# Splitting the first 64 rows of a recommendation tower into two tiles of 32 rows, with ScalarE copies and SyncE's transfers put in another order

## The chip, the cores and the metric

The kernel runs on one core of one Trainium2 chip. The metric is the device time of one execution in microseconds (us). Engines are named as the profile names them: PE is TensorE, DVE is VectorE, ACT is ScalarE, POOL is GpSimd, SP is SyncE, which here only issues DMAs.

## What is computed

512 rows each pick one line of 32 numbers from 32 tables. Two layers of crossed products follow, then a small dense tower.

```python
e = jnp.stack([tbl_0[ids[:, 0]], ..., tbl_31[ids[:, 31]]], axis=1)   # 512 x 32 fields x 32 dims
# twice, with filters W of (1, 32*m, 128):
z = jnp.einsum('bhd,bmd->bhmd', x0, prev)
cur = relu(jnp.einsum('bpd,pn->bnd', z.reshape(b, h * m, d), W[0]))
# the sum over d of both layers' cur, joined with dense_ctx:
h = jnp.maximum(h @ W_top1 + b_top1, 0.0)
h = jnp.maximum(h @ W_top2 + b_top2, 0.0)
y = h @ W_top3
```

## The kernel before

The 512 x 32 pairs of row and dimension are cut into 32 strips of 512 columns. A strip is 64 rows times 8 dimensions, so four strips (`PER_TILE`) belong to one row tile of 64 rows (`ROWS`). POOL gathers a row tile with 16 indirect DMAs (`gather`, L246 to L251): the 128 partitions hold 64 rows twice (`FOLD` = 2), once for fields 0 to 15 and once for 16 to 31. `EARLY` = 32 gathers, two tiles, stand ahead of all other work of POOL, and two more ahead of each later pair of blocks.

From the gathered tile PE turns x (`turn_x`), ACT copies it from PSUM (`copy_x`), and SP stores it to the scratch tensor `x_rows` in DRAM (`store_x`), where 16 fields are repeated behind the 32. Loads then bring each strip back in shifted forms: four DMAs `x_four`, four of 256 KB `x_shift` (`load_near`) and three of 64 KB `x_shift` (the far ones, L315). `load_shift` issues all eleven for one strip. For strip 0 ACT's own queue issues `x_four` and the far ones (L475, L479).

Layer 1 of strip a: ACT copies `x_four` to the PSUM bank `ps_four` (`copy_four`), DVE multiplies it with `x_shift` (`product`, z), PE sums into `ps0` (`layer1`), and ACT and DVE split the result in a high and a low part (`take_cur0`). Layer 2 is cut into 16 units a strip: for each, PE runs three matmuls into one of two banks `act_sums`, which ACT scales (`scale_quad`, L415, factors `xs`), and three into one of four banks `vec_sums`, which DVE chains onto `cur` (`chain_quads`, L587). POOL adds ACT's products of eight units to `part` (`add_pair`), with which DVE's chain of these eight begins. `xs` is a copy of the gathered tile in another layout (`take_xs`: four copies a tile, L400).

Every engine's instructions stand in a written order. After a prologue come steps a = -1 to 31 of 16 slots each. In step a the units of strip a run, ACT's being 10 to 13 units ahead (`LEAD`), and layer 1 of strip a + 2 runs between them, so that step -1 holds ACT's units 0 to 9 and layer 1 of strip 1, and DVE's units begin with step 0. In slot 11 (`FOUR_SLOT`) of step a ACT does `copy_four(a + 3)`; in step -1 that is strip 2. It waits for `four_in`, the landing of strip 2's `x_four`. The 13 loads of the dense tower's weights and inputs (`top_in`, L342 to L349), used at the end only, stand on SP's queue ahead of the first store.

Of the kernel before, what the change touches and what calls it, by code (L numbers as in the profile page):

```python
# [25 lines left out]

# [16 lines left out]
ROWS = 64  # L43
FOLD = P // ROWS
JOINED = FIELDS // FOLD
COLS = 512
DIMS = COLS // ROWS
BLOCKS = COLS // P
PER_TILE = DIM // DIMS
# [26 lines left out]
TURN_SLOT = 3  # L76
EARLY_TURN_SLOT = 2
# [7 lines left out]

def build_cin_tower(nc: bass.Bass, dense_t, ids, bases, table, w_top1, b_top1, w_top2, b_top2, w_top3,
                    w0_wide, w0_tall, w1, identity, same_row, out):
    TILES = ids.shape[1]
    B = TILES * ROWS
    STRIPS = TILES * PER_TILE  # L90
# [9 lines left out]
    with ExitStack() as ctx:  # L100
# [8 lines left out]

        ids_raw = sb("ids_raw", [P, TILES, JOINED], I32)  # L110
        bases_sb = sb("bases_sb", [P, JOINED], I32)
        ids_sb = sb("ids_sb", [P, TILES, JOINED], I32)
        emb = sb("emb", [P, TILES, JOINED, DIM])
        ident = sb("ident", [P, P])
        same_row_sb = sb("same_row_sb", [P, ROWS])
# [41 lines left out]
        DONE = (TILES - 1) * ROWS  # L157
# [53 lines left out]
        STORE_DMAS = FOLD + 1  # L211
        HALVES = [(f2 * JOINED, f2) for f2 in range(FOLD)] + [(FIELDS, 0)]
# [32 lines left out]
        def _(pool):  # L245
            def gather(n):  # L246
                t, f = n // JOINED, n % JOINED
                nc.gpsimd.indirect_dma_start(  # L248
                    out=emb[:, t, f, :], out_offset=None, in_=table,
                    in_offset=bass.IndirectOffsetOnAxis(ap=ids_sb[:, t, f:f + 1].bitcast(U32), axis=0),  # L250
                ).then_inc(gathered[t], DMA)  # L251
# [20 lines left out]
            for n in range(EARLY):  # L272
                gather(n)
            done, total = EARLY, TILES * JOINED
            for p in range(PAIRS):
                for n in range(done, min(done + GATHERS, total)):
                    gather(n)
                done += GATHERS
                add_pair(p)
# [3 lines left out]
        def _(sp):  # L283
            def store_x(t, first, last, stored, halves):

                strips = x_rows[t * PER_TILE + first:t * PER_TILE + last]
                at = strips[0, 0:1, :]
                for row, f2 in halves:
                    sp.dma_start(bass.AP(at.tensor, at.offset + row * COLS,
                                         [[ROWS, P], [(FIELDS + SHIFTS) * COLS, last - first], [1, ROWS]]),  # L290
                                 xt[:, first:last, f2 * ROWS:(f2 + 1) * ROWS]).then_inc(stored, DMA)
# [10 lines left out]
            def load_shift(a):  # L302
                t, s = a // PER_TILE, a % 2
                sp.wait_ge(x_stored, (t + 1) * STORE_DMAS * DMA)
# [45 lines left out]
            sp.wait_ge(x_copied, 1)  # L350
            store_x(0, 0, 1, first_stored, HALVES[:FOLD])
            sp.wait_ge(x_copied, 2)
            store_x(0, 1, PER_TILE, x_stored, HALVES)
            sp.wait_ge(first_stored, STORE_DMAS * DMA)
            load_near(0)
            sp.wait_ge(shift_in[0], SHIFT_DMAS * DMA)
            load_shift(1)
            for a in range(2, STRIPS):

                turn = turned_in(a - 3)  # L360
                if turn is not None:
                    sp.wait_ge(x_copied, turn + 2)
                    store_x(turn, 0, PER_TILE, x_stored, HALVES)
# [8 lines left out]
        def _(act):  # L372
            def copy_x(t, first=0, last=PER_TILE):
                act.wait_ge(x_turned, t + (2 if last == PER_TILE else 1))
                if t > 0:

                    act.wait_ge(first_stored, STORE_DMAS * DMA)
                    act.wait_ge(x_stored, t * STORE_DMAS * DMA)
# [12 lines left out]
            def take_xs(t, part):  # L391

                d2, f2 = divmod(part, FOLD)
                if part == 0:
                    act.wait_ge(gathered[t], JOINED * DMA)
                    if t >= 2:
                        act.wait_ge(chained, 2 * STTS * PER_TILE * (t - 1))
                        act.wait_ge(act_scaled, 2 * HALF * PER_TILE * (t - 1))
                dims = emb[f2 * ROWS:(f2 + 1) * ROWS, t].rearrange("p f (e two k) -> p f e two k", two=FOLD, k=PER_TILE)
                nc.scalar.copy(xs[d2 * ROWS:(d2 + 1) * ROWS, t % 2, f2 * JOINED:(f2 + 1) * JOINED],  # L400
                               dims[:, :, :, d2, :]).then_inc(xs_ready, 1)

            def scale_quad(j):
# [4 lines left out]
                if j % (2 * HALF * PER_TILE) == 0:  # L408
                    act.wait_ge(xs_ready, XS_PARTS * (c // PER_TILE + 1))
# [49 lines left out]
            for i in range(W1_PARTS):  # L459
                cols = slice(i * PART, (i + 1) * PART)  # L460
                act.wait_ge(w1_in[i], DMA)
                nc.scalar.copy(w1_hi[:, cols], w1_raw[:, cols]).then_inc(w1_high, 1)
            copy_x(0, 0, 1)
            at = x_rows[0, 0:1, :]
            act.wait_ge(x_copied, 1)
            row, f2 = HALVES[FOLD]
            act.dma_start(bass.AP(at.tensor, at.offset + row * COLS, [[ROWS, P], [1, ROWS]]),
                          xt[:, 0, f2 * ROWS:(f2 + 1) * ROWS]).then_inc(first_stored, DMA)
            copy_x(0, 1, PER_TILE)
            for part_of in range(XS_PARTS):  # L470
                take_xs(0, part_of)
            act.wait_ge(first_stored, STORE_DMAS * DMA)
# [4 lines left out]
            for copy in range(FAR_ROWS // FIELDS):  # L477
# [26 lines left out]
        def _(dve):  # L504
# [89 lines left out]
            def step(a):  # L594
                if a >= 0 and a % PER_TILE == 0:
# [226 lines left out]
```

## Time and profile before

| what | value |
|---|---|
| three runs | 891.13, 891.25 (median), 891.40 us |
| profiled execution, its own time | 891.34 us |
| its span, first to last instruction | 889.5 us |
| outside the span | 1.84 us |
| PE busy | 854.1 us, 96% of the span |
| POOL, DVE, ACT busy | 721.7 (81%), 749.0 (84%), 658.0 us (74%) |
| first matmul of layer 2 | starts at 44.61 us |
| first matmul for DVE (step 0) | starts at 57.77 us |

Times in the trace count from the span's start. From 57.8 us to 862 us PE is busy in nearly every microsecond. What is not PE's work lies ahead of that and behind it, so a change in the first 58 us is worth what it moves the 57.77 us, less what PE has to wait in the steps behind.

### The profile page before, as it was taken

How to read it: one execution, taken by the hardware profiler on the slowest of the kernel's cores; microseconds unless marked ns; L12 is line 12 of the kernel's file. 1: busy time of each engine (PE TensorE's matmuls, PEld its weight loads, DVE VectorE, ACT ScalarE, POOL GpSimd, SP SyncE). 2: the span in 40 equal slices, each digit the busy share in tenths (PEclk: the TensorE clock that was granted, in tenths of full speed). 3: DMA queues.
4: the chain of work that ended last, by engine and by line, in shares of the span. 5: the costliest groups of instructions: out<-in, count | busy, mean ns of one | idle time of the engine just before them, and what ended most of it. 6: DMA issues, size and time to landing. Idle time of an engine off the chain costs nothing.

```text
span 889.5 us, 13353 instructions
## 1 busy us (share of the span) xinstructions
PE 854.1 (96%) x3482; PEld 648.2 (73%) x3482; DVE 749.0 (84%) x2296; ACT 658.0 (74%) x2200; POOL 721.7 (81%) x452
## 2 busy tenths in 40 slices
PE   0699999999999999999999999999999999999998
PEld 0267777777777777777777777777777777777874
DVE  0457898898988999888998989888989889899883
ACT  2187778777877788777878778777888778777752
POOL 6779988988888888888888888888887767777770
DMA  8770632016330442206330253305411063300000
GB/s 186 158 160 4 154 74 60 15 23 138 71 72 3 98 96 42 68 4 157 70 72 3 49 111 72 72 4 124 98 41 36 11 143 69 69 1 1 1 1 0
DMA packets 41521, 58.51 MB, mean 66 GB/s; under 512 B 22148, under 2 KB 29668, under 8 KB 37349
## 3 DMA queue, kind: packets, MB, share of 16 engines
q1 hardware_dynamic: 36869, 55.07, 27.1%
q0 software_dynamic: 4096, 2.11, 1.9%
q10 hardware_dynamic: 480, 0.49, 0.2%
q8 instruction: 27, 0.44, 0.2%
q14 instruction: 49, 0.40, 0.2%
HBM read 54.49 MB, written 3.15 MB: 65 GB/s over the span
## 4 chain that ended last, share of the span: by engine, by line
PE 94%; POOL 2%; DMA 1%; ACT 1%; issue 1%; DVE 0%; ACTq 0%; SPq 0%
PE vec_sums L671 13%; PE vec_sums L672 13%; PE vec_sums L673 13%; PE act_sums L671 13%; PE act_sums L673 13%; PE act_sums L672 13%; PE ps L661 12%; POOL emb L248 2%; PE ps L665 1%; PE vec_sums L775 1%; DMA x_shift<-x_rows 1%; ACT scaled L415 0%; PE ps L654 0%; DMA emb<-table,ids_sb 0%; DMA bases_sb<-bases 0%
## 5 line engine op out<-in xcount | busy, mean ns | idle before, releaser
L415 ACT ACTIVATE scaled<-act_sums,xs 128x128 f32<-128x128 f32 x2048 | 585.0, 369 | 170.8 <-PE act_sums L673 170.1
L587 DVE SCALAR_TENSOR_TENSOR cur<-vec_sums,xs,cur 128x128 f32<-128x128 f32 x1920 | 522.7, 341 | 38.3 <-PE vec_sums L673 36.7
L260 POOL TENSOR_TENSOR scaled<-scaled 128x1024 f32<-128x1024 f32 x192 | 461.0, 2401 | 96.1 <-ACT scaled L415 90.5
L671 PE MATMUL vec_sums<-w_lo,cur_hi 128*128 128x512 f32 x512 | 251.2, 491 | 0.3 <-DVE cur L587 0.3
L671 PE MATMUL act_sums<-w_lo,cur_hi 128*128 128x512 f32 x512 | 201.5, 394 | 2.9 <-DVE cur_lo L534 1.5
L672 PE MATMUL vec_sums<-w_hi,cur_hi 128*128 128x512 f32 x512 | 200.3, 391 | 0.0
L673 PE MATMUL vec_sums<-w_hi,cur_lo 128*128 128x512 f32 x512 | 200.1, 391 | 0.0
L673 PE MATMUL act_sums<-w_hi,cur_lo 128*128 128x512 f32 x512 | 199.8, 390 | 0.0
L672 PE MATMUL act_sums<-w_hi,cur_hi 128*128 128x512 f32 x512 | 199.5, 390 | 0.0
L248 POOL DMA_INDIRECT emb<-table,ids_sb x128 | 122.9, 960 | 34.7 <-issue 25.3
L661 PE MATMUL ps<-z,w 128*128 128x512 f32 x256 | 130.4, 592 | 2.0 <-DVE z L521 2.0
L671 PEld LDWEIGHTS vec_sums<-w_lo,cur_hi 128*128 128x128 f32 x512 | 96.3, 188 | 45.8 <-DVE cur L587 16.9
L672 PEld LDWEIGHTS vec_sums<-w_hi,cur_hi 128*128 128x128 f32 x512 | 96.4, 188 | 44.7 <-issue 29.8
L671 PEld LDWEIGHTS act_sums<-w_lo,cur_hi 128*128 128x128 f32 x512 | 96.2, 188 | 27.5 <-ACT scaled L415 4.0
L672 PEld LDWEIGHTS act_sums<-w_hi,cur_hi 128*128 128x128 f32 x512 | 96.1, 188 | 21.4 <-issue 1.0
L673 PEld LDWEIGHTS vec_sums<-w_hi,cur_lo 128*128 128x128 f32 x512 | 96.1, 188 | 21.4
L673 PEld LDWEIGHTS act_sums<-w_hi,cur_lo 128*128 128x128 f32 x512 | 96.1, 188 | 20.0
L263 POOL TENSOR_TENSOR scaled<-scaled 128x512 f32<-128x512 f32 x64 | 90.4, 1413 | 5.0
L521 DVE TENSOR_TENSOR z<-x_shift,ps_four 128x1024 f32<-128x1024 f32 x64 | 77.3, 1207 | 12.2 <-DMA x_shift<-x_rows 7.8
L587 DVE SCALAR_TENSOR_TENSOR cur<-vec_sums,xs,part 128x128 f32<-128x128 f32 x128 | 41.1, 342 | 30.3 <-PE vec_sums L673 29.6
L661 PEld LDWEIGHTS ps<-z,w 128*128 128x128 f32 x256 | 48.2, 189 | 14.7 <-DVE z L521 3.4
L268 POOL TENSOR_TENSOR part<-scaled 128x256 f32<-128x256 f32 x64 | 47.2, 737 | 5.0
(69 smaller groups left out, 310.7 us busy)
## 6 DMA issues: line engine op xcount, KB each, us to landing
x_shift<-x_rows SPq DMA_DIRECT2D x128, 256.0 KB, 5.0
x_four<-x_rows SPq DMA_DIRECT2D x124, 64.0 KB, 2.0
x_shift<-x_rows SPq DMA_DIRECT2D x93, 64.0 KB, 5.2
x_rows<-xt SPq DMA_DIRECT2D x21, 128.0 KB, 2.2
emb<-table,ids_sb POOLq DMA_INDIRECT x128, 2.5
scaled<-w SPq DMA_DIRECT2D x4, 512.0 KB, 6.6
wt<-W_top SPq DMA_DIRECT2D x2, 512.0 KB, 6.0
x_rows<-xt SPq DMA_DIRECT2D x3, 96.0 KB, 2.1
```

What stands on the lines that cost most here:

```text
L248: nc.gpsimd.indirect_dma_start(out=emb[:, t, f, :], out_offset=None, in_=table, in_offset=bass.IndirectOffsetOnAxis(ap=ids_sb[:, t, f:f + ...
L260: nc.gpsimd.tensor_tensor(total, total, halves[:, n], ALU.add).then_inc(part_added, 1)
L263: nc.gpsimd.tensor_tensor(total[:, :, 0:2 * MAPS], total[:, :, 0:2 * MAPS], total[:, :, 2 * MAPS:4 * MAPS], ALU.add).then_inc(part_added, 1)
L268: nc.gpsimd.tensor_tensor(part[:, p % 2], four[:, :, 0], four[:, :, 1], ALU.add).then_inc(part_added, 1)
L415: last = nc.scalar.activation(scaled[:, p % 2, q, e % 2, i * MAPS:(i + 1) * MAPS], act_sums[:, j % ACT_BANKS, i * MAPS:(i + 1) * MAPS], AC ...
L521: nc.vector.tensor_tensor(z[:, tiles], x_shift[:, s, tiles], ps_four[:].unsqueeze(1).to_broadcast([P, ST // 2, COLS]), ALU.mult).then_inc( ...
L587: nc.vector.scalar_tensor_tensor(out=cur1[:, c % 2, e, :], in0=vec_sums[:, unit % VEC_BANKS, i * MAPS:(i + 1) * MAPS], scalar=factor(c, QU ...
L661: nc.tensor.matmul(ps0[:], w0[:, t, :], z[:, 1 + t, :], start=(t == 0), stop=False)
L665: nc.tensor.matmul(ps0[:], w0_far[:], far[:], start=False, stop=True).then_inc(l0_done, 1)
L671: nc.tensor.matmul(bank, hi, w1_lo[:, maps], start=True, stop=False)
L672: nc.tensor.matmul(bank, hi, w1_hi[:, maps], start=False, stop=False)
L673: return nc.tensor.matmul(bank, lo, w1_hi[:, maps], start=False, stop=True)
```

## The change

- Row tiles may differ in size. The first two have 32 rows, each gathered by 8 indirect DMAs (fold 4), with two strips each; tiles of 64 rows as before follow. Strip 0 so needs 8 gathers, not 16. `EARLY` is 24, and the first two pairs are preceded by four gathers each.
- A tile of 32 rows needs 16 small copies for `xs` instead of four. Of tile 0's, 4 stand behind the last quarter of `w1_hi` and 12 behind ACT's DMA issues; of tile 1's, 7 stand behind `copy_four(0)` and 9 in slots 7 to 15 of step 0.
- ACT casts three of four quarters of `w1_hi` ahead of the first `copy_x` and the fourth behind. DVE no longer waits for tile 0's gathers before it makes `w1_lo`.
- SP: strip 0's stores (4, and 2 by ACT), strip 0's near loads, then strip 1's stores, strip 1's loads, and behind these the 13 loads for the dense tower. Tile 1's stores, which strip 2 needs, follow them.
- Tile 1 (strips 2 and 3) is turned in slot 7 of step -1 by PE and copied there by ACT. Before, strip 2 belonged to tile 0.
- Index bases come as 128 x 128 words, not 128 x 16, and ids are added in two parts. `same_row` has a 32-row and a 64-row form; the last pooling turn takes eight tiles instead of seven.

```diff
-ROWS = 64
...
+SMALL, LARGE = 32, 64
+SMALL_TILES = 2
...
+W1_EARLY = 3
+XS_EARLY = 4
+XS_AHEAD = 7
+EARLY = 24
 GATHERS = 2
+CATCH_UP = 2
...
+FIRST_TURN_SLOT = 7
...
+def row_tiles(batch):
+
+    tiles, row, strip, gather = [], 0, 0, 0
+    while row < batch:
+        rows = SMALL if len(tiles) < SMALL_TILES else LARGE
+        fold = P // rows
+        dims = COLS // rows
+        tiles.append(Tile(row, rows, fold, FIELDS // fold, dims, DIM // dims, strip, gather, FIELDS // fold))
+        row, strip, gather = row + rows, strip + DIM // dims, gather + FIELDS // fold
+    return tiles
...
+        turn_steps = {tile.strip - 3: t for t, tile in enumerate(tiles) if t > 0}
+        xs_steps = {tile.strip - 2: t for t, tile in enumerate(tiles) if t > 0}
...
+                more = GATHERS + (2 if p < CATCH_UP else 0)
+                for n in range(done, min(done + more, ALL_GATHERS)):
                     gather(n)
-                done += GATHERS
+                done += more
                 add_pair(p)
...
+            sp.wait_ge(x_copied, 1)
+            store_x(0, 0, 1, first_stored, parts(tiles[0])[:tiles[0].fold])
+            sp.wait_ge(first_stored, FIRST_STORES * DMA)
+            load_near(0)
+            sp.wait_ge(x_copied, 2)
+            store_x(0, 1, tiles[0].strips, x_stored, parts(tiles[0]))
+            sp.wait_ge(shift_in[0], SHIFT_DMAS * DMA)
+            load_shift(1)
             for m in range(M1):
...
-            sp.wait_ge(x_copied, 1)
-            store_x(0, 0, 1, first_stored, HALVES[:FOLD])
-            sp.wait_ge(x_copied, 2)
-            store_x(0, 1, PER_TILE, x_stored, HALVES)
-            sp.wait_ge(first_stored, STORE_DMAS * DMA)
-            load_near(0)
-            sp.wait_ge(shift_in[0], SHIFT_DMAS * DMA)
-            load_shift(1)
...
+                    if a == 0 and XS_AHEAD <= slot < copies[1] - copies[0]:
+                        take_xs(1, slot)
+                    if slot in XS_SLOTS and factors is not None and factors > 1:
+                        take_xs(factors, XS_SLOTS.index(slot))
+                    if slot == (TURN_SLOT if a >= 0 else FIRST_TURN_SLOT) and turn is not None:
+                        copy_x(turn, 0, tiles[turn].strips)
...
-            dve.wait_ge(gathered[0], JOINED * DMA)
```

SP's queue in the prologue, before. `scaled<-w` are the four quarters of the layer-2 filter, `x_rows<-xt` are stores, and rows 15 to 22 are eight loads for the dense tower:

```order
14 L338 DMA scaled<-w 128x8x128 x4
15 L342 DMA ctx_sb<-dense_t 16x512
...
24 L345 DMA wt<-W_top 128x4x256
...
27 L349 DMA bt<-b_top 128x2x1
28 L289 DMA x_rows<-xt 128x64 x2
29 L289 DMA x_rows<-xt 128x3x64 x3
30 L297 DMA x_shift<-x_rows 32x2048 x4
31 L310 DMA x_four<-x_rows 32x512 x4
32 L297 DMA x_shift<-x_rows 32x2048 x4
33 L315 DMA x_shift<-x_rows 32x512 x3
34 L310 DMA x_four<-x_rows 32x512 x4
```

The same place after the change:

```order
14 L380 DMA scaled<-w 128x8x128 x4
15 L331 DMA x_rows<-xt 128x32 x4
16 L339 DMA x_shift<-x_rows 32x2048 x4
17 L331 DMA x_rows<-xt 128x32 x6
18 L352 DMA x_four<-x_rows 32x512 x4
19 L339 DMA x_shift<-x_rows 32x2048 x4
20 L357 DMA x_shift<-x_rows 32x512 x3
21 L392 DMA ctx_sb<-dense_t 16x512
...
33 L399 DMA bt<-b_top 128x2x1
34 L331 DMA x_rows<-xt 128x2x32 x6
35 L352 DMA x_four<-x_rows 32x512 x4
```

Strip 2's `x_four` (row 34 before, 35 after) stood right behind strip 1's loads. Now 13 loads for the dense tower and six stores stand between them, and SP waits ahead of the stores for ACT's copy and behind them for their landing.

ACT from its own DMA issues to the end of step -1, before. Four `scaled` rows are one unit; row 14 is `copy_four(1)`, row 16 `copy_four(2)`:

```order
8 L475 DMA x_four<-x_rows 32x512 x4
9 L479 DMA x_shift<-x_rows 32x512 x3
10 L424 COPY ps_four<-x_four 128x512
11 L432 CAST far<-z 96x512
12 L389 ACTIVATE cur_hi<-ps 128x512
13 L415 ACTIVATE scaled<-act_sums,xs 128x128 x12
14 L424 COPY ps_four<-x_four 128x512
15 L415 ACTIVATE scaled<-act_sums,xs 128x128 x12
16 L424 COPY ps_four<-x_four 128x512
17 L415 ACTIVATE scaled<-act_sums,xs 128x128 x4
18 L432 CAST far<-z 96x512
```

ACT after, the same stretch from the second row on:

```order
10 L528 DMA x_shift<-x_rows 32x512 x3
11 L441 COPY xs<-emb 32x32x2 x12
12 L464 COPY ps_four<-x_four 128x512
13 L441 COPY xs<-emb 32x32x2 x7
14 L472 CAST far<-z 96x512
15 L431 ACTIVATE cur_hi<-ps 128x512
16 L455 ACTIVATE scaled<-act_sums,xs 128x128 x8
17 L421 COPY xt<-ps 128x256
...
20 L455 ACTIVATE scaled<-act_sums,xs 128x128 x12
21 L464 COPY ps_four<-x_four 128x512
22 L455 ACTIVATE scaled<-act_sums,xs 128x128 x4
```

Nineteen small copies stand around `copy_four(0)`, and row 17, the copy of tile 1 out of PSUM, now stands four units ahead of `copy_four(2)` (row 21), which needs what SP stores from it.

## Rows read from the trace of the kernel before

**Rows 1.** The page: busy time by engine (part 1), chain that ended last (part 4).

```profile
PE 854.1 (96%) x3482; PEld 648.2 (73%) x3482; DVE 749.0 (84%) x2296; ACT 658.0 (74%) x2200; POOL 721.7 (81%) x452
...
PE 94%; POOL 2%; DMA 1%; ACT 1%; issue 1%; DVE 0%; ACTq 0%; SPq 0%
```

**Rows 2.** Timeline: start us, us, engine, line, what [idle before <-what ended it].

```profile
12.73 0.94 POOL L248 DMA_INDIRECT emb<-table,ids_sb  x1 [0.30 <-issue]
...
18.63 1.04 ACT L462 CAST w_hi<-scaled 128x1024 fp32r<-128x1024 f32 x1 [1.93 <-DMA scaled<-w]
...
22.72 0.94 POOL L248 DMA_INDIRECT emb<-table,ids_sb  x1 [0.30 <-issue]
...
25.51 4.63 DVE L634 TENSOR_TENSOR w_lo<-scaled,w_hi 128x1024 fp32r<-128x1024 f32 x4 [14.14 <-DMA emb<-table,ids_sb]
...
25.62 0.46 PE L654 MATMUL act_sums<-ident,emb 128*128 128x128 f32 x1 [25.62 <-DMA emb<-table,ids_sb]
...
26.41 2.39 SPq L289 DMA_DIRECT2D x_rows<-xt  x5
...
27.19 1.26 ACT L400 COPY xs<-emb 64x256 f32<-64x256 f32 x3
27.85 1.97 POOL L248 DMA_INDIRECT emb<-table,ids_sb  x1 [0.30 <-issue]
```

**Rows 3.** DMA issues from 12.5 to 13.5 us, the eighth gather: last column landing us.

```profile
emb<-table,ids_sb POOLq DMA_INDIRECT x1, 6.6
```

**Rows 4.** Timeline, strip 0 from DRAM to the first matmul of layer 2.

```profile
28.39 0.33 ACTq L475 DMA_DIRECT2D x_four<-x_rows  x1
...
28.50 8.62 PE L751 MATMUL vec_sums<-w,ident 128*128 128x512 f32 x16 [1.79 <-DMA x_rows<-xt]
...
35.03 0.59 ACT L424 COPY ps_four<-x_four 128x512 f32<-128x512 f32 x1 [6.16 <-DMA x_four<-x_rows]
...
37.89 1.22 DVE L521 TENSOR_TENSOR z<-x_shift,ps_four 128x1024 f32<-128x1024 f32 x1 [7.76 <-DMA x_shift<-x_rows]
...
39.17 3.71 PE L661 MATMUL ps<-z,w 128*128 128x512 f32 x8 [2.04 <-DVE z L521]
...
44.61 0.47 PE L671 MATMUL act_sums<-w_lo,cur_hi 128*128 128x512 f32 x1 [1.50 <-DVE cur_lo L534]
```

**Rows 5.** Timeline of SP: second and last dense-tower load, strip 1's first, strip 2's first.

```profile
13.61 0.42 SPq L343 DMA_DIRECT2D wt_ctx<-W_top  x1
...
18.88 0.51 SPq L349 DMA_DIRECT2D bt<-b_top  x1
...
37.89 1.71 SPq L310 DMA_DIRECT2D x_four<-x_rows  x4
...
43.33 1.76 SPq L310 DMA_DIRECT2D x_four<-x_rows  x4
```

**Rows 6.** Timeline of SP in step 1: a tile's stores, and the load behind them.

```profile
93.08 1.73 SPq L289 DMA_DIRECT2D x_rows<-xt  x3
...
96.66 1.72 SPq L310 DMA_DIRECT2D x_four<-x_rows  x4
```

**Rows 7.** DMA issues from 50 to 60 us: KB each, median us to landing.

```profile
x_four<-x_rows SPq DMA_DIRECT2D x4, 64.0 KB, 2.4
```

**Rows 8.** Timeline, step -1: `copy_four(2)` on ACT, and PE's first matmul of step 0.

```profile
52.53 0.61 ACT L424 COPY ps_four<-x_four 128x512 f32<-128x512 f32 x1
...
57.77 0.39 PE L671 MATMUL vec_sums<-w_lo,cur_hi 128*128 128x512 f32 x1
```

**Rows 9.** Timeline, step 0: DVE's units 8 and 9; PE's unit 12 for DVE.

```profile
72.57 0.35 DVE L587 SCALAR_TENSOR_TENSOR cur<-vec_sums,xs,part 128x128 f32<-128x128 f32 x1 [0.77 <-POOL part L268]
...
74.38 0.35 DVE L587 SCALAR_TENSOR_TENSOR cur<-vec_sums,xs,part 128x128 f32<-128x128 f32 x1 [1.46 <-PE vec_sums L673]
...
79.65 0.80 PE L671 MATMUL vec_sums<-w_lo,cur_hi 128*128 128x512 f32 x1
```

**Rows 10.** Windows, step 0: us, busy PE, PEld, DVE, ACT, POOL, PEclk, DMA share, GB/s.

```profile
57.80:83.80 26.00, 26.00 (x107) 19.54 (x106) 20.11 (x61) 21.26 (x75) 24.11 (x16) 1.00 0.13 28
```

More of the change, by code:

```diff
@@ L27 @@
+from collections import namedtuple
 from contextlib import ExitStack
@@ L83 @@
 DMA = 16
+Tile = namedtuple("Tile", "row rows fold joined dims strips strip gather gathers")
+def row_tiles(batch):
[7 more added lines that the diff above has]
+    return tiles
 def build_cin_tower(nc: bass.Bass, dense_t, ids, bases, table, w_top1, b_top1, w_top2, b_top2, w_top3,
                     w0_wide, w0_tall, w1, identity, same_row, out):
-    TILES = ids.shape[1]
-    B = TILES * ROWS
-    STRIPS = TILES * PER_TILE
+    B = dense_t.shape[1]
+    STRIPS = B * DIM // COLS
+    ALL_GATHERS = ids.shape[1]
+    tiles = row_tiles(B)
+    TILES = len(tiles)
+    home = [t for t, tile in enumerate(tiles) for _ in range(tile.strips)]
     CTX = dense_t.shape[0]
@@ L283, in _, with store_x @@
         def _(sp):
[L284 to L288, printed above, removed]
+            def store_x(t, first, last, stored, pieces):
+                tile = tiles[t]
+                rows = tile.rows
+                at = x_rows[tile.strip + first, 0:1, :]
+                for row, f2 in pieces:
                     sp.dma_start(bass.AP(at.tensor, at.offset + row * COLS,
-                                         [[ROWS, P], [(FIELDS + SHIFTS) * COLS, last - first], [1, ROWS]]),
-                                 xt[:, first:last, f2 * ROWS:(f2 + 1) * ROWS]).then_inc(stored, DMA)
+                                         [[rows, P], [(FIELDS + SHIFTS) * COLS, last - first], [1, rows]]),
+                                 xt[:, first:last, f2 * rows:(f2 + 1) * rows]).then_inc(stored, DMA)
             def load_near(a):
@@ L391, in take_xs @@
             def take_xs(t, part):
-                d2, f2 = divmod(part, FOLD)
                 if part == 0:
-                    act.wait_ge(gathered[t], JOINED * DMA)
+                    act.wait_ge(gathered[t], tiles[t].gathers * DMA)
                     if t >= 2:
[L397 to L401, printed above, removed]
+                        act.wait_ge(chained, 2 * STTS * tiles[t - 1].strip)
+                        act.wait_ge(act_scaled, 2 * HALF * tiles[t - 1].strip)
+                into, dims = copy_factors(t, part)
+                nc.scalar.copy(into, dims).then_inc(xs_ready, 1)
             def scale_quad(j):
@@ L648, in _, with turn_x @@
         def _(pe):
-            def turn_x(t, first=0, last=PER_TILE):
-                pe.wait_ge(gathered[t], JOINED * DMA)
-                dims = emb[:, t].rearrange("p f (i k) -> p k (f i)", k=PER_TILE)
+            def turn_x(t, first, last):
+                tile = tiles[t]
+                pe.wait_ge(gathered[t], tile.gathers * DMA)
+                dims = embedded(tile).rearrange("p f (i k) -> p k (f i)", k=tile.strips)
                 for k in range(first, last):
@@ L724, in step @@
                         pe.wait_ge(pooled1_t_ready, TILES - 1)
-                        for t in range(TILES - 1):
-                            one = nc.tensor.matmul(ps_four[:, t * ROWS:(t + 1) * ROWS], pooled1_t[:, t, :],
-                                                   same_row_sb[:], start=True, stop=True)
+                        for t, tile in enumerate(tiles[:-1]):
+                            same = same_row_sb[:, 0:SMALL] if tile.rows == SMALL else same_row_sb[:, SMALL:]
+                            one = nc.tensor.matmul(ps_four[:, tile.row:tile.row + tile.rows], pooled1_t[:, t, :], same,
+                                                   start=True, stop=True)
                         one.then_inc(pooled1_turned, 1)
```

162 lines of the change are left out of this document (92 added, 70 removed).

## The prediction

> **What bounds the kernel now.** I read the page first. PE is busy 96% of the span and 94% of the chain that ended last is PE [rows 1], so the middle of the kernel is bound by PE's own work, which the change leaves as it is. What can move is the time before the first matmul of step 0, which starts at 57.77 us [rows 8]. Then I read the timeline of these 58 us, looking only for what each first instruction waited for. Three waits carry it. PE stands for 25.6 us until the sixteenth gather has landed; POOL issues one every 1.25 us (12.73 to 22.72 us for eight) [rows 2]. DVE's first product waits for strip 0's loads until 37.89 us [rows 4]. From there 6.72 us lead to the first layer-2 matmul at 44.61 us, and 13.16 more to 57.77 us, in which ACT's units and `copy_four(2)` at 52.53 us lie [rows 4, 8].
>
> The sum is made against the profiled execution's own 891.34 us, 1.84 us above its span of 889.5 us and 0.09 us above the median of 891.25 us. A measurement of this kernel tells about 0.2% (1.8 us) from no change.
>
> **Step A, eight gathers fewer.** By POOL's pace alone this is 8 x 1.25 = 10.0 us. But the eighth gather, issued at 12.73 us, took 6.6 us to land [rows 3], against about 2.8 us for the last (22.72 to PE's start at 25.62 us, less a little) [rows 2], because it shares the DMA engines with the 2 MB of `scaled<-w`, whose last quarter reached ACT at 18.63 us [rows 2]. That load is issued as before. So tile 0 is complete at 12.73 + 6.6 = 19.3 us, not at 15.6 us. A gain of 6.2 us, not 10.
>
> One thing may add to it. `w_lo` on DVE loses its wait and its first quarter now runs from about 12.8 us, beside the eighth gather. Before, of the gathers issued while DVE made `w_lo` (25.51 to 30.14 us), one took 1.97 us instead of 0.94 us [rows 2]. The eighth may so be up to 1.03 us late; I take 0.1 us, since its landing is set by the transfers and not by its issue: 19.4 us.
>
> The Trainium skill (DMA: Bandwidth & Descriptors, The descriptor swizzle) says that GpSimd writes the gather's descriptors to SBUF state from which DVE's two-port mode locks it out. The 1.97 us row agrees with that. If the rule struck the eighth gather in full, the sum would end 0.9 us later.
>
> **Step B, stores of strip 0.** From PE's start to SP's first store took 0.79 us (25.62 to 26.41 us) [rows 2], so SP stores at 20.2 us. ACT has done its third quarter of `w_hi` by then. The first of ACT's loads followed the stores' issue by 1.98 us (26.41 to 28.39 us) [rows 2, 4] with two SP stores; four make two issues more, 2 x 0.48: 23.15 us. The 0.48 us an issue is (18.88 - 13.61)/11 [rows 5]. In these 2.9 us ACT issues two stores, copies strip 1, casts the last quarter (1.04 us) and makes four small copies; a copy of 256 elements took 0.42 us [rows 2], a quarter-size one surely no more. That fits to within some 0.3 us, so I cost it at nothing; without that cover it is those 0.3 us.
>
> **Step C, loads of strip 0.** Before, they took 9.50 us (28.39 to 37.89 us) [rows 4]. Now SP's near loads no longer stand behind three stores of strips 1 to 3, which ended 0.41 us after ACT's first load issue (26.41 + 2.39) [rows 2] and whose packets shared the engines. Bounds: 9.5 us if only the bytes count, and 7.1 us if all of such a store group's 3.6 us from first issue to landing ([rows 6], 93.08 to 96.66 us), less what lay ahead, came off. I take 8.25 us, nearer to the upper end, as the 1.45 MB to load stay the same. z can start at 31.4 us, 6.5 us earlier. The first layer-2 matmul, 6.72 us behind, comes at 38.1 us. PE's warming matmuls (8.62 us) [rows 4] from 23.2 us end at 31.8 us, ahead of layer 1. The twelve copies for `xs` run while ACT waits for `x_four`, as it did for 6.16 us [rows 4]; seven more fall between `copy_four(0)` and the far cast. Nothing for both.
>
> **Step D, the new chain to `copy_four(2)`.** This is where most of the 6.5 us are given back. ACT does `copy_four(2)` 7.92 us behind the first layer-2 matmul (52.53 - 44.61) [rows 4, 8] and would now want to at 38.1 + 7.9 + 0.4 for the tile-1 copy = 46.4 us. Strip 2 was in tile 0 and long loaded. Now SP must come past all this, counted from z's start at 31.4 us:
> - strip 1's eleven loads: 43.33 - 37.89 = 5.44 us [rows 5];
> - thirteen dense-tower loads, 13 x 0.48 = 6.25 us [rows 5];
> - six stores of tile 1 and their landing: the three of rows 6 took 1.73 us to issue and 3.58 us until the next load, so landing is 1.85 us behind the issue; six at 0.5 us and 1.85 us are 4.85 us. ACT's copy that they need is done by about 42 us and does not hold SP, who comes to them at 43.1 us;
> - four `x_four` loads, the last issued 1.28 us behind the first [rows 6], landing in 2.4 us [rows 7]: 3.7 us.
>
> Sum 20.2 us, so `copy_four(2)` runs at 51.6 us: 0.9 us earlier than before, and ACT has stood 5.2 us. Behind ACT's wait are its scaling of unit 6 and all later ones; PE has two banks `act_sums` and stops after unit 7. Some comes back. PE has done unit 7 and three of four layer-1 matmuls meanwhile, so that only ACT's units 6 and 7 and the far cast (1.14 + 0.6 + 1.14 us) and PE's last unit and far matmul stand between. I count 4.3 us from `copy_four(2)` to step 0 instead of 57.77 - 52.53 = 5.24 us [rows 8]: 0.95 us more gained. Step 0 starts at 55.9 us, 1.9 us earlier.
>
> Product 2 in step 0 isn't late next: it ran at 62.7 us, about 5 us behind step 0's start, so would want to at 61 us; SP has issued strip 2's eleven loads by 47.95 + 5.44 = 53.4 us, and some 5 us to landing make 58.5 us.
>
> **Step E, steps 0 and later.** POOL makes two gathers more ahead of pair 1: 2.5 us. Pair 1's `part` came at 72.5 us and DVE waited 0.77 us for it, but then 1.46 us for PE until 74.38 us; the banks are needed again by unit 12 at 79.65 us [rows 9]. Delayed by 2.5 us, the two units' chains end near 77.3 us, over 2 us ahead of that. Nothing. Nine copies of ACT fall into slots 7 to 15 of step 0, where ACT was busy 21.26 of 26.00 us [rows 10]. Bound above 9 x 0.42 = 3.8 us uncovered, below nothing; ACT's 4.7 idle us cover them on the whole, not in each slot. I take 0.3 us. The pooling turn at the end has one small matmul pair more, 0.1 us.
>
> Sum: 1.9 - 0.3 - 0.1 = 1.5 us. 891.34 - 1.5 = 889.8 us (889.75 us against the median).
>
> **The rivals.** (1) Small gain, the forecast: 889.8 us, from 888.9 to 891.0 us with the usual play of 1 us in A to D. Chance 0.45.
>
> (2) The chain of D at its floor: strip 0's loads take 7.1 us (1.15 us less), issues stay at 0.47 us, landings at 1.6 and 1.9 us (0.8 us less). `copy_four(2)` at 49.6 us gives 887.8 us. For it: SP finds the queues nearly empty when it starts. Against: two 512 KB loads stand right ahead of the stores. Chance 0.26. If the wait didn't bind at all, the 6.5 us would stay, 885.2 us; the issue count of D speaks against it. Chance 0.04.
>
> (3) Slower: tile 1's stores queue behind the dense-tower loads. These 1.3 MB and a thousand 4-byte pieces are issued at 36.8 to 43.1 us; if they still drain at 46 us, the stores, now in 128-byte runs, land about 2.5 us later and `copy_four(2)` is at 54.1 us. That alone makes 892.3 us. But PE would then stand from about 48.9 to 55.8 us, and a stop can cost pace as well. Before, after standing until 28.50 us, sixteen passes took 8.62 us, while eight passes after a wait of 2.04 us took 3.71 us, 0.46 each, which makes 7.4 us for sixteen [rows 4]: 1.2 to 1.7 us lost to a slow start, though the profile has the granted clock at 1.00. Together 893.8 us. It decides from a `copy_four(2)` at 53.5 us on with the slow start. For it: the two 512 KB loads right ahead of the stores. Against: at 3.6 us a tile's stores went quickly [rows 6]. Chance 0.20.
>
> (4) Only the slow start, after the stop of over 4 us that the forecast has: 889.8 + 1.5 = 891.3 us. Chance 0.05.
>
> The Trainium skill (TensorE: Matmul & The Clock Gate, Part 1) says that a pause of PE that is long enough lets the array fall back from 2.4 to 1.2 GHz until it has been busy again. Before shows slow passes only after the first long stand; no row of it shows a stop of 4 us in the middle.
>
> **The numbers.** Faster by over 0.2% (under 889.5 us): (2), and 0.1 of (1), 0.40 in all. Within: the rest of (1) and (4), 0.40. Slower (over 893.0 us): (3), 0.20. The range runs from below (2), 887.0 us, into (3), 893.5 us, and leaves out the uncovered wait of (2) and the upper half of (3).
>
> **What the profile after shows.** The transposes start near 19.4 us (A); the first product near 31.4 us (C); ACT's `copy_four(2)` with some 5 us of idle ahead, ended by `x_four`, near 51.6 us, and PE idle about 4 us there (D); step 0 at about 55.9 us; no idle of DVE for `part` that stops PE (E). If `x_four` of strip 2 is no wait of ACT's, D is wrong and the gain over 5 us; if DVE's product 2 waits for loads, their landing was misjudged.

## The result, and the profile after

| | before | after |
|---|---|---|
| median of 20 runs each | 891.28 us | 892.59 us |
| lowest to highest | 890.46 to 891.86 | 891.44 to 893.58 |
| profiled execution, its span | 891.34, 889.5 us | 893.02, 891.2 us |
| step 0 starts | 57.77 us | 58.46 us |

The ratio is 1.0015, with a 95% interval of 1.0008 to 1.0022: the kernel is slower by about 0.15%, where 889.8 us, a gain, was forecast. 892.59 us lies in the range of 887.0 to 893.5 us and within the 0.2% called no change. The profiled execution takes 0.4 us more than its median, and the times below are its own.

The page after answers to [rows 1]. PE's busy time grew by 3.2 us for two matmuls more, and in the row of the granted clock the third of the 40 slices (44.6 to 66.8 us) reads 8 and not 9: PE was slower for a while.

```profile
PE 857.3 (96%) x3484; PEld 649.3 (73%) x3484; DVE 752.4 (84%) x2299; ACT 664.4 (75%) x2229; POOL 723.4 (81%) x452
...
PEclk9989999999999999999999999999999999999999
...
PE 93%; SPq 2%; DMA 2%; POOL 1%; issue 1%; ACT 0%; DVE 0%; ACTq 0%
```

The timeline of the first 60 us (start us, us, engine, line, what [idle before <- what ended it]) holds the answers to [rows 2, 4, 8] in one piece:

```profile
17.24 0.46 PE L710 MATMUL act_sums<-ident,emb 128*128 128x128 f32 x1 [17.24 <-DMA emb<-table,ids_sb]
...
18.03 1.77 SPq L331 DMA_DIRECT2D x_rows<-xt  x4
...
21.23 1.73 SPq L339 DMA_DIRECT2D x_shift<-x_rows  x4
...
24.48 3.24 ACT L441 COPY xs<-emb 32x64 f32<-32x64 f32 x12 [3.37 <-issue]
...
31.24 1.22 DVE L574 TENSOR_TENSOR z<-x_shift,ps_four 128x1024 f32<-128x1024 f32 x1 [9.84 <-DMA x_shift<-x_rows]
...
37.97 0.47 PE L727 MATMUL act_sums<-w_lo,cur_hi 128*128 128x512 f32 x1 [1.50 <-DVE cur_lo L587]
...
43.43 3.85 SPq L331 DMA_DIRECT2D x_rows<-xt  x6
...
48.59 1.71 SPq L352 DMA_DIRECT2D x_four<-x_rows  x4
...
51.92 0.59 ACT L464 COPY ps_four<-x_four 128x512 f32<-128x512 f32 x1 [5.75 <-DMA x_four<-x_rows]
...
53.64 0.79 PE L727 MATMUL act_sums<-w_lo,cur_hi 128*128 128x512 f32 x1 [4.68 <-ACT scaled L455]
...
55.08 1.91 PE L717 MATMUL ps<-z,w 128*128 128x512 f32 x2
...
58.46 0.40 PE L727 MATMUL vec_sums<-w_lo,cur_hi 128*128 128x512 f32 x1
```

The first layer-2 matmul is 6.6 us earlier than before (37.97 against 44.61 us [rows 4]). Then everything waits for strip 2: `copy_four(2)` is only 0.6 us earlier than in [rows 8], ACT having stood 5.75 us, and PE 4.68 us. From that copy to step 0 it takes 6.54 us, where before took 5.24 us and the forecast had 4.3 us. The windows of that stretch say why (us, then busy PE, PEld, DVE, ACT and POOL with counts, granted clock, DMA share, GB/s):

```profile
48.00:50.00 2.00, 0.96 (x3) 0.13 (x1) 0.00 (x0) 0.00 (x0) 0.95 (x1) 1.00 0.16 35
50.00:52.00 2.00, 0.00 (x0) 0.00 (x0) 0.00 (x0) 0.08 (x1) 0.00 (x0) 0.89 0.76 184
52.00:54.00 2.00, 0.36 (x1) 0.36 (x2) 0.00 (x0) 2.00 (x7) 0.00 (x0) 0.50 1.01 250
54.00:56.00 2.00, 2.00 (x5) 1.19 (x5) 0.68 (x1) 1.78 (x8) 0.81 (x1) 0.50 0.98 207
56.00:58.00 2.00, 2.00 (x5) 1.27 (x4) 0.00 (x0) 0.47 (x2) 1.92 (x2) 0.50 1.09 280
58.00:60.00 2.00, 2.00 (x9) 1.61 (x8) 0.02 (x1) 1.63 (x5) 1.78 (x3) 0.90 1.11 239
```

The granted clock fell from 1.00 to 0.50, from 2.4 to 1.2 GHz, during PE's stop and stayed there until about 58 us. All 20 runs of the changed kernel have it: the mean clock of each is 0.996 or 0.998, where the kernel before has 1.000 in each of the 55 runs beside the experiments. In four busy microseconds PE got ten matmuls done; from 58 us on it did nine in two.

### The profile page after: what moved, and what is told of

Its sections match the earlier page's. It is cut to its first block, busy times and chain, and to the rows that moved or that the text cites. A ratio compares the mean times of both kernels' runs of the same rounds, so it can differ in the third digit from the quotient of the medians.

```text
span 891.2 us, 13402 instructions
## 1 busy us (share of the span) xinstructions
PE 857.3 (96%) x3484; PEld 649.3 (73%) x3484; DVE 752.4 (84%) x2299; ACT 664.4 (75%) x2229; POOL 723.4 (81%) x452
## 3 DMA queue, kind: packets, MB, share of 16 engines
q1 hardware_dynamic: 38453, 55.15, 26.5%
## 4 chain that ended last, share of the span: by engine, by line
PE 93%; SPq 2%; DMA 2%; POOL 1%; issue 1%; ACT 0%; DVE 0%; ACTq 0%
PE vec_sums L727 13%; PE vec_sums L728 13%; PE vec_sums L729 13%; PE act_sums L727 13%; PE act_sums L729 13%; PE act_sums L728 13%; PE ps L717 12%; DMA x_rows<-xt 1%; PE ps L721 1%; POOL emb L286 1%; PE vec_sums L832 1%; SPq L331 1%; DMA emb<-table,ids_sb 0%; PE ps L710 0%; SPq L339 0%
```

## The experiments

Each kernel is the changed one with the edit shown, if nothing else is said. Ratios are against the kernel before, run beside it on the same chip; its median there was 891.30 us for e1 to e4, 890.99 us for e5 to e8 and 891.23 us for e9 and e10, so differences of medians between these groups are uncertain by some 0.3 us. The times in the last three columns are each from one profiled execution. "The rest" is the span behind step 0's start; kernels that differ only ahead of step 0, such as before and e8, or e2 and e3, agree in it within 0.1 us.

| kernel | median us | ratio, 95% interval | `copy_four(2)` [ACT idle] | step 0 at | the rest |
|---|---|---|---|---|---|
| before | 891.28 | | 52.53 [none] | 57.77 | 831.7 |
| after | 892.59 | 1.0008 to 1.0022 | 51.92 [5.75] | 58.46 | 832.7 |
| e1 filler matmuls | 890.61 | 0.9987 to 1.0005 | 51.12 [5.55] | 55.41 | 833.4 |
| e4 copies in the stop | 891.88 | 0.9997 to 1.0015 | 52.37 [4.10] | 58.58 | 832.4 |
| e5 dense loads in front | 890.71 | 0.9990 to 1.0008 | 51.61 [2.62] | 55.91 | 833.3 |
| e2 dense loads late | 888.04 | 0.9949 to 0.9976 | 48.61 [2.74] | 52.92 | 833.3 |
| e8 before, dense loads late | 890.55 | 0.9987 to 1.0005 | 51.53 [none] | 56.76 | 831.7 |
| e3 also turned early | 886.04 | 0.9927 to 0.9954 | 46.27 [0.91] | 50.58 | 833.3 |
| e6 stores late | 887.87 | 0.9952 to 0.9979 | 48.93 [3.48] | 53.22 | 833.4 |
| e7 gathers spread | 885.22 | 0.9923 to 0.9950 | 46.13 [0.58] | 50.67 | 832.7 |
| e9 gathers wait | 889.12 | 0.9966 to 0.9989 | 49.37 [none] | 54.61 | 832.7 |
| e10 copies ahead | 884.87 | 0.9916 to 0.9943 | 46.27 [0.79] | 50.60 | 832.5 |

**e1: PE kept busy in its stop.** In slot 14 of step -1, where PE stood, five fp32 matmuls fill a bank that the next unit overwrites. Nothing waits for them.

```diff
+                    if a == -1 and slot == 14:
+                        for n in range(5):
+                            nc.tensor.matmul(vec_sums[:, 2, :], ident[:], w0[:].rearrange("p t n -> p (t n)"),
+                                             start=True, stop=True)
```

> The changed kernel (892.6 us) with five extra fp32 matmuls of 512 columns, thrown away, put in where PE stands 4.7 us in step -1. PE has no less to wait for. Theory (the stop costs PE its clock): the granted clock stays 1.00 from 51 to 58 us, step 0 starts 4.3 us behind copy_four(2), at 56.2 to 56.6 us instead of 58.5, and the run is 2 us faster: 890.5 us. Rival (the clock falls for another reason, or the slow stretch is hidden by ACT anyway): clock still 0.50 there, or step 0 at 58.5 us or later, 892.6 us or more.

The median is 890.61 us, 1.98 us under the changed kernel. Its timeline, with the filler as the profile counts it (ten passes), and one window behind it:

```profile
48.20 4.46 PE L767 MATMUL vec_sums<-w,ident 128*128 128x512 f32 x10
...
51.12 0.59 ACT L464 COPY ps_four<-x_four 128x512 f32<-128x512 f32 x1 [5.55 <-DMA x_four<-x_rows]
...
55.41 0.40 PE L727 MATMUL vec_sums<-w_lo,cur_hi 128*128 128x512 f32 x1
```

```profile
51.00:58.00 7.00, 6.83 (x25) 4.27 (x24) 1.64 (x3) 6.82 (x23) 3.55 (x2) 1.00 1.04 251
```

ACT waits as long as before, 5.55 us for the same loads, but the clock stays at 1.00, and `copy_four(2)` is followed by step 0 in 4.29 us, which is the 4.3 us of the forecast. With the stop it was 6.54 us: the fallen clock costs 2.25 us. The other 0.8 us of step 0's 3.05 us is `copy_four(2)` itself, which stood earlier in this execution for no reason that the edit gives: 0.44 us of it is there already at the transposes, at 16.80 us. And 0.65 us was lost again in the rest. All 11 runs of e1 have a mean clock of 1.000.

**e4: the nine factor copies moved out of step 0 into ACT's stop.**

```diff
-                    if a == 0 and XS_AHEAD <= slot < copies[1] - copies[0]:
-                        take_xs(1, slot)
...
+                    if slot == FOUR_SLOT and a == -1:
+                        for part_of in range(XS_AHEAD, copies[1] - copies[0]):
+                            take_xs(1, part_of)
```

> The nine copies of tile 1's factors that stood in slots 7 to 15 of step 0 are made ahead of copy_four(2), while ACT stands 5.75 us for it. Theory (they put ACT behind and PE waits 0.3 us in step 1, and more in step 0): 0.3 to 0.7 us faster, 892.1 us. Rival (they were hidden): 892.6 us. copy_four(2) and the clock as in the changed kernel in both.

891.88 us, 0.71 us under the changed kernel by the medians; in the spans it is 0.2 us (891.0 against 891.2 us), with 0.3 us less in the rest. The 0.3 us are in step 1, which takes 26.09 us here, 26.44 us after and 26.07 us before. So the copies cost what step E took for them and are not where the loss is.

**e5: the dense tower's loads back in their old place**, ahead of the first store; all else as changed.

```diff
+            for m in range(M1):
...
+                sp.dma_start(bt2[:], b_top2.rearrange("(k p) -> p k", p=P)).then_inc(top_in, DMA)
             sp.wait_ge(x_copied, 1)
             store_x(0, 0, 1, first_stored, parts(tiles[0])[:tiles[0].fold])
...
             load_shift(1)
-            for m in range(M1):
...
-                sp.dma_start(bt2[:], b_top2.rearrange("(k p) -> p k", p=P)).then_inc(top_in, DMA)
```

> The changed kernel with the 13 dense-tower loads back in their old place, ahead of strip 0's stores. Theory on step A (the eighth gather landed after 6.6 us in the kernel before because these loads shared the DMA engines with it, beside the layer-2 filter): the transposes start near 19.3 us again instead of 17.2, the first product at 32.5 to 33.5 us. SP's chain to copy_four(2) then has no dense-tower loads in it, as in e2: copy_four(2) at 50 to 51.5 us, little or no slow clock, 889.5 to 890.5 us. Rival (the filter load alone sets the gather's landing): transposes at 17.2 us and the run like e2, 888.0 us.

```profile
18.12 0.46 PE L710 MATMUL act_sums<-ident,emb 128*128 128x128 f32 x1 [18.12 <-DMA emb<-table,ids_sb]
...
24.41 1.71 SPq L339 DMA_DIRECT2D x_shift<-x_rows  x4
...
34.07 1.22 DVE L574 TENSOR_TENSOR z<-x_shift,ps_four 128x1024 f32<-128x1024 f32 x1 [11.82 <-DMA x_shift<-x_rows]
...
38.57 1.35 SPq L357 DMA_DIRECT2D x_shift<-x_rows  x3
...
43.78 0.42 ACT L421 COPY xt<-ps 128x256 f32<-128x256 f32 x1
...
44.23 3.04 SPq L331 DMA_DIRECT2D x_rows<-xt  x6
...
51.61 0.59 ACT L464 COPY ps_four<-x_four 128x512 f32<-128x512 f32 x1 [2.62 <-DMA x_four<-x_rows]
```

890.71 us, 1.9 us better than the changed kernel by the medians, 1.4 us by the ratios. The transposes start 0.9 us later than after, where 2 us were expected, the first product 2.8 us later, at 34.07 us, and yet `copy_four(2)` comes 0.3 us earlier. SP has done strip 1's loads at 39.92 us and then stands until 44.23 us for ACT's copy of tile 1, which ended at 41.4 us after and ends at 44.2 us here: with the dense tower's loads out of the way, the copy holds the stores of tile 1. So the loads' new place bought 2.8 us at the first product, ACT then stood for all of it, and in that longer wait the clock fell. ACT's wait is 2.62 us here, PE's stop 1.54 us, the clock 1.00, and step 0 follows `copy_four(2)` in 4.30 us. One of the ten runs of e5 has a mean clock of 0.998 instead of 1.000; it took 892.72 us, 1.6 us more than any other of the ten.

**e2: the thirteen loads behind those of strip 2**, where nothing in the prologue needs SP any more.

```diff
             load_shift(1)
-            for m in range(M1):
...
                 load_shift(a)
+                if a == 2:
+                    for m in range(M1):
...
```

> The 13 loads for the dense tower are issued behind strip 2's loads, nothing else moves. Theory (SP's queue is what copy_four(2) waits for): SP is then held by ACT's copy of tile 1 at 41.4 us, stores 41.4 to 44.5, landed at 46.3, x_four landed at 49.6 us. copy_four(2) at 49.6 instead of 51.9 us, PE's stop about 2.4 us, clock 1.00, step 0 at 53.9 to 54.5 us: 888.3 us. Rival (the stores and their landing set it, not the 13 issues, since the transfers that stand ahead are strip 1's own): copy_four(2) at 51 us or later, at most 1 us gained.

```profile
41.10 3.06 SPq L331 DMA_DIRECT2D x_rows<-xt  x6
...
45.38 1.71 SPq L352 DMA_DIRECT2D x_four<-x_rows  x4
...
48.61 0.59 ACT L465 COPY ps_four<-x_four 128x512 f32<-128x512 f32 x1 [2.74 <-DMA x_four<-x_rows]
...
50.32 0.50 PE L728 MATMUL act_sums<-w_lo,cur_hi 128*128 128x512 f32 x1 [1.67 <-ACT scaled L456]
```

888.04 us, 4.55 us under the changed kernel and 3.2 us under the one before: of the 5.5 us that step 0 gains on after, 3.3 us are `copy_four(2)` and 2.2 us the clock, since PE stops for 1.67 us only. The stores gain less than the 6.25 us of issues taken away, because they now wait for ACT's copy of tile 1 (SP's stores start at 41.10 us).

**e8: the same move in the kernel before.** Does the gain come from the loads alone?

> The kernel before (64-row tiles) with only its 13 dense-tower loads issued behind strip 2's loads. Theory: the sixteenth gather is bound by POOL's pace, issued at 22.7 us, and lands a little earlier at most; 891.0 us, 0.3 us gained at most. So the gain of e2 and e3 comes of the split together with SP's order. Rival (the dense-tower loads alone were what delayed the start): 889 us or less.

```profile
24.75 0.46 PE L655 MATMUL act_sums<-ident,emb 128*128 128x128 f32 x1 [24.75 <-DMA emb<-table,ids_sb]
```

890.55 us, against 890.99 us for the kernel before beside it; the interval includes no change. The last gather lands 0.9 us earlier than in [rows 2] and step 0 starts 1.0 us earlier in the profiled execution, more than the 0.3 us expected, and the rest is the same. That is all: there SP waits for the gathers and not for its own issues. The place of the loads is worth much only once the gathers come early.

**e3: tile 1 also turned and copied earlier**, on top of e2: right behind layer 1 of strip 0, through a bank of `vec_sums` that is free there, and no longer in slot 7 of step -1.

```diff
-            return act_sums[:, 0] if (first, last) == (0, 1) else ps0[:]
+            return act_sums[:, 0] if (first, last) == (0, 1) else vec_sums[:, 1] if (first, last) == (0, 2) else ps0[:]
...
-                    if slot == (TURN_SLOT if a >= 0 else FIRST_TURN_SLOT) and turn is not None:
+                    if a >= 0 and slot == TURN_SLOT and turn is not None:
...
             take_cur0(0)
+            copy_x(1, 0, tiles[1].strips)
...
             layer1_far(0)
+            turn_x(1, 0, tiles[1].strips)
```

> As e2, and tile 1 is turned by PE right behind strip 0's layer 1 into a free PSUM bank and copied by ACT ahead of step -1. Theory: SP stores tile 1 right behind strip 1's loads at 37.1 us, x_four lands near 45.5 us, ahead of the 46.4 us at which ACT comes to copy_four(2). The wait is gone, step 0 starts 13.2 us behind the first layer-2 matmul at 38.0 to 38.5 us, at 51.5 us, and all 6.5 us stay: 885.5 us. Rival: DVE's product 2 or the stores behind strip 1's 1.4 MB come late instead and leave 2 us or more of a stop: 887.5 us.

```profile
36.30 0.37 ACT L422 COPY xt<-vec_sums 128x256 f32<-128x256 f32 x1
...
36.69 2.94 SPq L331 DMA_DIRECT2D x_rows<-xt  x6
...
46.27 0.59 ACT L465 COPY ps_four<-x_four 128x512 f32<-128x512 f32 x1 [0.91 <-DMA x_four<-x_rows]
```

886.04 us, where 885.5 us was expected. ACT's wait is down to 0.91 us and step 0 starts at 50.58 us, 7.2 us ahead of the kernel before. Of these, 1.6 us don't reach the end: the rest takes 833.3 us instead of 831.7 us. One place of it is step 3, 26.5 us long instead of 25.6 us, in which PE's weight loads wait for DVE's chain. In the waits of 120 to 160 us (engine, tile, line, what for: total us, times, longest):

```profile
PEld vec_sums L729 <- DVE cur L644: 2.0, 6, 0.6
```

**e7: the four extra gathers spread** over pairs 0 to 3, one each, on top of e3.

```diff
-CATCH_UP = 2
+CATCH_UP = 4
...
-                more = GATHERS + (2 if p < CATCH_UP else 0)
+                more = GATHERS + (1 if p < CATCH_UP else 0)
```

> e3 (886.0 us) with the four gathers that are made up ahead of pairs 0 and 1 spread one each over pairs 0 to 3. In e3 the steps behind step 0 take 1.6 us longer than in the kernel before, 0.9 us of it in step 3, where PE waits for DVE. Theory (POOL comes late with its sums since the added gathers put it 5 us back): 0.3 to 0.9 us faster, 885.4 us. Rival (the reductions of the ninth tile on DVE, and ACT's nine copies, cost it): 886.0 us, step 3 as long as in e3.

```profile
PEld vec_sums L729 <- DVE cur L644: 1.1, 4, 0.4
```

885.22 us; the rest 832.7 us, 0.6 us less than e3's, and step 3 takes 25.8 us. So two gathers more ahead of one pair do cost something in a kernel whose step 0 starts early, where step E had them at nothing.

**e6: the stores of strip 1 kept out of strip 0's loads**, on top of e3. This and the next ask why those loads took 10.0 us.

```diff
             load_near(0)
+            sp.wait_ge(shift_in[0], SHIFT_DMAS * DMA)
             sp.wait_ge(x_copied, 2)
             store_x(0, 1, tiles[0].strips, x_stored, parts(tiles[0]))
-            sp.wait_ge(shift_in[0], SHIFT_DMAS * DMA)
```

> e3 (886.0 us) with strip 1's six stores issued behind the landing of strip 0's loads, not behind their issue. Theory on step C (the six stores of 128-byte runs slow strip 0's loads, whose first product waits from 20.6 us to 30.5 us): the loads take 8.3 instead of 9.9 us, the first product comes at 29.0 us, but strip 1's loads start some 4 us behind that at 33 us instead of 31.4, and all SP does comes 1.6 us later: strip 2's x_four at 48.5 us against a want of 45 us. 887.0 us. Rival (the loads are slow by their own bytes and the gathers): first product at 30.5 us, and strip 1's and 2's loads some 4 us late: 889 us or more.

```profile
20.94 1.73 SPq L339 DMA_DIRECT2D x_shift<-x_rows  x4
...
30.67 1.22 DVE L576 TENSOR_TENSOR z<-x_shift,ps_four 128x1024 f32<-128x1024 f32 x1 [9.55 <-ACT ps_four L465]
```

From SP's first near load to the product it takes 9.73 us without those stores, against 9.92 us in e3 (20.62 to 30.54 us) and 10.01 us after (21.23 to 31.24 us); 8.3 us was the theory. The same stretch takes 9.51 us in e4 and 9.80 us in e2, which change nothing in it, so 0.2 or 0.3 us is within what executions differ by. The stores are not the reason. Moved, they delay strip 1 and cost some 2 us against e3.

**e9: POOL stops after 14 gathers until strip 0 has landed**, on top of e7.

```diff
             for n in range(EARLY):
+                if n == 14:
+                    pool.wait_ge(shift_in[0], SHIFT_DMAS * DMA)
```

> e7 (885.2 us) with POOL waiting ahead of its fifteenth gather for the landing of strip 0's loads, so that the loads of strip 0 share the DMA engines with no gather issued after 21 us. A look at step C only. Theory (the gathers, issued every 1.25 us beside them, slow strip 0's loads): from SP's first near load at 21.0 us the first product comes in 8.2 us or less instead of 9.8 us. Rival (the loads take that by themselves): 9.5 us or more. POOL's later sums are put back in both, so the whole run is slower, some 888 to 892 us.

```profile
20.93 1.73 SPq L341 DMA_DIRECT2D x_shift<-x_rows  x4
...
30.28 1.22 DVE L578 TENSOR_TENSOR z<-x_shift,ps_four 128x1024 f32<-128x1024 f32 x1 [9.12 <-DMA x_shift<-x_rows]
```

```profile
36.00:44.00 8.00, 4.98 (x11) 3.30 (x12) 1.97 (x3) 3.94 (x13) 6.11 (x7) 0.59 0.66 125
```

9.35 us, against 9.78 us in e7: the gathers beside the loads explain 0.4 us at most, hardly more than what executions differ by. The edit itself costs 3.9 us, since ACT now waits 4.82 us for tile 1's gathers, the first layer-2 matmul comes at 40.24 us, and the clock falls again, to 0.59 on the mean of 36 to 44 us. The stop in which it falls is shorter than the one after:

```profile
37.00:37.50 0.50, 0.00 (x0) 0.00 (x0) 0.30 (x1) 0.17 (x1) 0.50 (x1) 0.91 1.01 213
...
37.94 0.79 PE L725 MATMUL ps<-far,w_far 96*128 96x512 f32 x1 [2.67 <-DVE far L585]
```

It is 2.67 us long, and the clock goes down near 37.4 us, some 2.2 us into it. In the changed kernel a stop of 2.62 us, ahead of layer 1 of strip 0, left the clock at 1.00 (this row is from after):

```profile
32.51 3.71 PE L717 MATMUL ps<-z,w 128*128 128x512 f32 x8 [2.62 <-DVE z L574]
```

So the length of a stop alone does not tell whether the clock falls. Strip 1's stores and the gathers both taken away together weren't tried, and what else holds the loads at 9 us or more stays open.

**e10: six of the nine factor copies ahead of step -1**, on top of e7.

```diff
             copy_x(1, 0, tiles[1].strips)
+            for part_of in range(XS_AHEAD, XS_AHEAD + 6):
+                take_xs(1, part_of)
...
-                    if a == 0 and XS_AHEAD <= slot < copies[1] - copies[0]:
+                    if a == 0 and XS_AHEAD + 6 <= slot < copies[1] - copies[0]:
```

> e7 (885.2 us) with six of the nine copies that stood in step 0 made ahead of step -1, where ACT stands 1.8 us for the first unit. Theory (as in e4, each copy in step 0 puts ACT behind, and PE waits for some): 0.2 us faster, 885.0 us. Rival (six copies of 0.27 us are 1.6 us and come into the first unit's way): 885.2 us or slower, the first scaling later than 0.97 us behind PE's first matmul.

```profile
36.77 1.61 ACT L442 COPY xs<-emb 32x64 f32<-32x64 f32 x6
...
38.41 3.34 ACT L456 ACTIVATE scaled<-act_sums,xs 128x128 f32<-128x128 f32 x12
```

884.87 us, the lowest median: 0.9929 of the kernel before (0.9916 to 0.9943), and 7.7 us under the changed one. Its interval and e7's overlap, so whether these copies gain 0.3 us is not shown. The six copies hold ACT's first scaling back to 1.06 us behind the first layer-2 matmul, and step 0 still starts at 50.60 us, because ACT waits there for strip 2 anyway.

## Why the prediction was wrong, step by step

**A, mis-sized.** 19.4 us was forecast, 17.24 us measured. The eighth gather landed in 4.3 us instead of the 6.6 us of [rows 3], as the issues of 12.5 to 13.5 us show:

```profile
emb<-table,ids_sb POOLq DMA_INDIRECT x2, 4.3
```

(The row takes in the seventh gather; the eighth, issued at 12.91 us, was in use at 17.24 us.) The 6.6 us were put down to the layer-2 filter alone. The dense tower's loads stood on the queue then too, and the change moved them away. e8 moves nothing else in the kernel before, and there the same gather lands in 4.8 us:

```profile
emb<-table,ids_sb POOLq DMA_INDIRECT x1, 4.8
```

So these loads explain 1.8 of the 2.3 us; with them in front again in the changed kernel (e5) it is 5.6 us, 1.3 us more than after. The other 0.5 to 1.0 us weren't separated.

The cost that the prediction set at 0.1 us, of DVE making `w_lo` beside the gathers' issue, was larger: POOL took 1.45 us for the eighth after, 1.94 us in e5, and 0.94 us in e3, where it began just ahead of DVE. The sentence of the Trainium skill that the prediction put beside it (DMA: Bandwidth & Descriptors; it stands in the section SWDGE vs HWDGE vs iDMA) agrees with these three; whether `w_lo` runs in DVE's two-port mode no run here shows.

**B, right to 0.3 us.** From the first store to the near loads took 3.20 us (18.03 to 21.23 us), forecast 2.95 us.

**C, missed.** 8.25 us were taken, from bounds of 7.1 and 9.5 us; measured were 10.0 us, above both. By e6 and e9 strip 1's stores and the gathers are at most 0.3 and 0.4 us of it; the cause stays open. A's miss and C's cancel: the product starts at 31.24 us (forecast 31.4 us), and layer 2 at 37.97 us (38.1 us). That these two came out right is luck.

**D up to the copy, right.** The chain over SP's queue was forecast to end at 51.6 us, with 5.2 us of idle ahead of it: measured 51.92 and 5.75 us. Its terms missed by less than 1 us each: SP came to strip 1's loads 0.89 us behind the product, taken as nothing, issued them in 5.00 instead of 5.44 us, and saw `x_four` landed in 3.33 instead of 3.7 us. Removing thirteen issues from the chain (e2) and then making its stores early (e3) moved the copy by 3.3 and 2.3 us more, so that this is the chain that holds it is shown. Of rival (3), stores landing 2.5 us late behind the dense tower's loads, little came: the six stores and their landing took 5.16 us (43.43 to 48.59 us), forecast 4.85 us. In e2, with none of these loads ahead, they took 4.28 us (41.10 to 45.38 us), so the effect was 0.9 us at most.

**D from the copy to step 0: the step that failed.** "I count 4.3 us from `copy_four(2)` to step 0": it took 6.54 us. The count itself is right, as e1, e2 and e5 have 4.29, 4.31 and 4.30 us, but only for a PE at full clock, and the same step D had PE stand for over 4 us. The prediction priced that as rival (4), at 1.5 us and with a chance of 0.05, since before showed slow passes only after its first long stand [rows 4] and no stop of 4 us in the middle. The mechanism was named and left out of the sum; its size was 2.25 us. The Trainium skill (TensorE: Matmul & The Clock Gate, Part 1), by which a long enough pause takes the array back from 2.4 to 1.2 GHz, agrees with the 0.50 of the windows after, and should have made the slow start part of the likeliest case, since the forecast contained the pause.

**E, too small.** 0.4 us forecast (0.3 and 0.1), 1.0 us measured behind step 0 (832.7 against 831.7 us). The nine copies are 0.3 us of it, in step 1 (e4), as taken. Another 0.3 us are in step 3, 25.84 us instead of 25.56 us, and the last 0.3 us further on; their causes are open. The two gathers more ahead of pair 1 were costed at nothing. e7 puts such gathers at 0.6 us where step 0 starts at 50.6 us, but its step 3, with the gathers spread, takes the same 25.84 us as after, so no run shows that they cost anything in the changed kernel itself. PE's weight loads also wait for ACT in step 1, and these waits are gone in e4:

```profile
87.22 0.19 PEld L727 LDWEIGHTS act_sums<-w_lo,cur_hi 128*128 128x128 f32 x1 [0.29 <-ACT scaled L455]
```

There are three such, 0.7 us together, which partly lie under matmuls still running.

In the span, 891.2 us stands against the forecast's 888.0 us (889.8 less 1.84 us). The 3.2 us are 0.3 for the copy, 2.25 for the clock and 0.6 for E.

So why does a tile complete 8.4 us earlier give nothing? 6.6 us of it reach layer 2. From there to `copy_four(2)` it takes 13.95 us instead of 7.92 us, which is the wait for strip 2 and leaves 0.6 us. Behind the copy 0.95 us would come back, but the fallen clock takes 2.25 us, which puts step 0 0.7 us later than before, and the later steps take 1.0 us more: 1.7 us in the span.

## What to carry to other kernels

When a change makes the front of a prologue earlier, follow the in-order queue of the engine that issues the transfers to the next datum: what is put behind the first critical load is put ahead of the second, and here thirteen loads of 0.48 us an issue, not wanted until the end, were worth 4.55 us by their place alone, the clock's part included (e2). A stop of PE is priced twice, by its length and by the clock behind it, so a forecast that contains a stop of some 4 us must contain the slower matmuls too, and one of 2.67 us was enough in e9. Where such a stop can't be removed, a few matmuls with no reader, in a bank that is overwritten anyway, keep the clock; that gave back 2.25 us ahead of step 0 here, and 2.0 us in the median.

## What was not expected of the hardware

- A stop of 4.68 us took the granted clock to 0.50 until some 4.4 us after PE's restart; a matmul's later passes took 0.63 us instead of 0.40 us. A stop of 2.67 us also took it to 0.50 in e9, while stops of 2.62 us (after, at 29.9 us) and 1.67 us (e2) left it at 1.00.
- In the prologue, sixteen warming passes took 8.62 us before [rows 4] at a granted clock shown as 1.00, while e1's ten passes took 4.46 us, which makes 7.1 us for sixteen, and sixteen at the end of the kernel before took 7.10 us. The recorded clock doesn't show the slow start there; it does show that of step -1.
- A gather's landing depends on what else is queued: 6.6 us before, 4.8 us in e8, which only moves the dense tower's loads away, and 4.3 us after, for the eighth in POOL's order.
- Loading strip 0's 1.45 MB took 9.35 to 10.0 us in the changed kernel and all nine variants of it, whatever was taken away beside it.
